# All layers by seven block products chained in one bank, with weight block sums formed on chip in every tile

**Trace summary.** One profiled execution on the slowest core, in us unless ns is written; L12 is line 12 of the kernel. 1 busy time (PEld: TensorE's weight loads), 2 busy tenths in 40 slices (PEclk: granted clock), 3 DMA queues, 4 the chain that ended last, 5 costly groups with the idle time before them and its releaser, 6 DMA issues.

```text
span 5013.1 us, 58213 instructions; the slowest of 8 cores (5008.1 to 5013.1 us)
## 1 busy us (share of the span) xinstructions
PE 4945.7 (99%) x23168; PEld 2261.9 (45%) x23168; DVE 1046.3 (21%) x1512; ACT 644.1 (13%) x1025; POOL 164.1 (3%) x164
## 2 busy tenths in 40 slices
PE   5999999999999999999999999999999999999999
PEld 2444444444444444444444444444444444444444
DVE  4532223322341000112034000021113400011101
ACT  0111110010111110000011111000001111100000
POOL 0000001100000000010000000010000000000000
PEclk9999999999999999999999999999999999999999
DMA  6777788885422222333432222223353222222325
GB/s 198 228 239 260 251 274 287 283 274 195 153 76 73 75 76 80 105 105 114 154 132 76 76 74 74 88 101 101 110 181 108 73 76 76 76 93 101 101 76 185
DMA packets 162840, 686.61 MB, mean 137 GB/s; under 512 B 18064, under 2 KB 18448, under 8 KB 140048
## 3 DMA queue, kind: packets, MB, share of 16 engines
q1 hardware_dynamic: 162576, 682.89, 41.3%
HBM read 556.99 MB, written 125.83 MB: 136 GB/s over the span
## 4 chain that ended last, share of the span: by engine, by line
PE 97%; DVE 1%; issue 1%; DMA 0%; POOL 0%; SPq 0%; DVEq 0%; POOLq 0%
PE ps L547 71%; PE ps L515 9%; PE ps L525 9%; PE ps L568 8%; PE pS L490 1%; DVE tmp L704 0%; PE pT L471 0%; PE pC L481 0%; PE pC L501 0%; DMA xr<-x 0%; DMA spks<-spk 0%; DVE xnb L607 0%; DVE bnx L595 0%; POOL rstd L767 0%; DVE bnx L596 0%
## 5 line engine op out<-in xcount | busy, mean ns | idle before, releaser
L547 PE MATMUL ps<-hbuf,ring 128*128 128x512 bf16 x8192 | 1798.6, 379 | 0.0
L547 PE MATMUL ps<-g1buf,ring 128*128 128x512 bf16 x8192 | 1777.2, 379 | 0.0
L547 PEld LDWEIGHTS ps<-g1buf,ring 128*128 128x128 bf16 x8192 | 800.9, 98 | 962.8
L547 PEld LDWEIGHTS ps<-hbuf,ring 128*128 128x128 bf16 x8192 | 805.0, 98 | 937.5
L515 PE MATMUL ps<-xnt,ring 128*128 128x512 bf16 x2048 | 485.1, 380 | 0.0
L525 PE MATMUL ps<-xnt,ring 128*128 128x512 bf16 x2048 | 483.8, 379 | 0.0
L568 PE MATMUL ps<-ring,hbuf 128*128 128x512 bf16 x2048 | 446.1, 379 | 2.0 <-DVE tmp L704 1.9
L755 ACT ACTIVATE hbuf<-ps,spks 128x512 bf16<-128x512 f32 x256 | 176.0, 688 | 1620.0 <-PE ps L547 1620.0
L642 DVE TENSOR_TENSOR sct<-pS,xbb 128x64 f32<-128x64 f32 x256 | 65.9, 257 | 1212.4 <-PE pS L490 1212.4
L515 PEld LDWEIGHTS ps<-xnt,ring 128*128 128x128 bf16 x2048 | 200.7, 98 | 242.9 <-issue 2.2
L740 ACT ACTIVATE th<-ps,s1h 128x512 f32<-128x512 f32 x256 | 175.9, 687 | 1042.6 <-PE ps L515 1042.6
(11 more groups left out here) (47 smaller groups left out, 637.5 us busy)
## 6 DMA issues: line engine op xcount, KB each, us to landing
ring<-h1b SPq DMA_DIRECT2D x192, 512.0 KB, 3.6
ring<-h2b SPq DMA_DIRECT2D x192, 512.0 KB, 3.9
stgx<-h2t SPq DMA_DIRECT2D x64, 1024.0 KB, 9.1
ring<-w3b SPq DMA_DIRECT2D x128, 512.0 KB, 4.2
stgx<-h1t SPq DMA_DIRECT2D x57, 1024.0 KB, 8.1
ring<-w12b SPq DMA_DIRECT2D x96, 512.0 KB, 3.2
stgg<-w12t SPq DMA_DIRECT2D x32, 1024.0 KB, 7.8
h1b<-ring SPq DMA_DIRECT2D x64, 512.0 KB, 9.2
```

What stands on the lines that cost most here:

```text
L547: i = e.matmul(ps[p][:], ring[v % NSLOT][:, (k % 16) * 128:(k % 16 + 1) * 128], src[:, k * T + f * HALF:k * T + (f + 1) * HALF], start=(k ...
```

**Starting point.**

| what | us |
|---|---|
| time, median of 3 executions (lowest, highest) | 5015.5 (5014.78, 5274.23) |
| the profiled execution's own time | 5014.64 |
| its span in the profile (slowest core; all cores 5008.1 to 5013.1) | 5013.1 |
| PE busy of the span | 4945.7 (99%) |
| DVE, ACT, POOL busy | 1046.3 (21%), 644.1 (13%), 164.1 (3%) |

**Task.**

```python
xn = layernorm(x)                                  # x: 16 x 2048 x 1024
state = tanh(state @ A.T + xn_t @ B.T)             # 128 states, along the sequence
attn = layernorm(states @ C.T + D * xn + xn) * gamma + beta
h = silu((xn @ w1.T) * s1) * ((xn @ w2.T) * s2)    # 1024 -> 4096
h = gelu((h @ h1.T) * sh1)                         # 4096 -> 4096
h = gelu((h @ h2.T) * sh2)                         # 4096 -> 4096
out = x + attn + (h @ w3.T) * s3                   # 4096 -> 1024
```

**Modification.** Each matrix product of the first and the two hidden layers, and the last layer of tiles 1 to 3, is cut into 2x2 blocks and done by seven block products in place of eight; the last layer of tile 0 keeps the eight. With weight blocks A and input blocks B the sums are S1 = A21 + A22, S2 = S1 - A11, S3 = A11 - A21, S4 = A12 - S2, and T1 = B12 - B11, T2 = B22 - T1, T3 = B22 - B12, T4 = B21 - T2. All sums are bf16, as the activations are. An output group is four blocks of 128 features by 512 rows. Its seven products go into three banks; the first of these takes five of them one after the other without being cleared, and ScalarE (`htake`) copies it out in between, where an output needs the value reached so far; VectorE adds the copies to banks (`hadd`). VectorE forms the T blocks (`pieces`) and the S blocks of each hidden weight group (`hsum`); in the first layer VectorE and GpSimd share the S blocks. For the last layer the S blocks are formed once, in tile 1, and stored. In tile 0 GpSimd issues the loads of the weights, which cast f32 to bf16 in the transfer straight into the ring, and the casts of VectorE are gone. Buffers lie in 11 slots of 16 KB per partition whose roles change by tile; the stage order and the background work (recurrence, branch, norm) stay. The core of the diff:

```diff
+POS = (("A11", "B11"), ("A12", "B21"), ("S2", "T2"), ("S3", "T3"), ("S1", "T1"), ("A22", "T4"), ("S4", "B22"))
+OPOS = (("A11", "B11", 0, 0), ("S2", "T2", 1, 0), ("S1", "T1", 1, 1), ("S4", "B22", 0, 1),
+        ("A12", "B21", 0, 0), ("S3", "T3", 1, 1), ("A22", "T4", 1, 0))
+QUAD = {"A11": (0, 0), "A21": (1, 0), "A22": (1, 1), "A12": (0, 1)}
...
-            elif s[0] == "hid":
-                p = (2 * m + f) % 4
...
-                for k in range(8 * q, 8 * q + 8):
...
-                    i = e.matmul(ps[p][:], ring[v % NSLOT][:, (k % 16) * 128:(k % 16 + 1) * 128],
-                                 src[:, k * T + f * HALF:k * T + (f + 1) * HALF], start=(k == 0), stop=(k == 31))
+    def tensor_engine(e):
+        def hidden(t, lay, m, pos):
+            x, y, z = banks(1 + lay, m)
+            u, w = POS[pos][1], POS[pos][0]
+            cur = RINGH[(t, lay, m)]
+            if pos == 0:
+                e.wait_ge(*loaded(t, cur["A11"], (lay, t, m, "A11")))
...
+            elif pos == 2:
+                e.wait_ge(a_h, n_ah(t, lay, m, "cp11"))
+                e.wait_ge(v_s, n_s(t, lay, m, 2))
...
+            elif pos == 4:
+                e.wait_ge(a_h, n_ah(t, lay, m, "cp21"))
+            elif pos == 5:
+                e.wait_ge(a_h, n_ah(t, lay, m, "cp22"))
+            else:
+                e.wait_ge(v_h, n_vh(t, lay, m, "add22"))
+                e.wait_ge(v_s, n_s(t, lay, m, 4))
+            out = (x, y, x, z, x, z, x)[pos]
+            rhs = operand(t, lay, u)
+            src = ring[cur[{"S3": "A21", "S4": "A12"}.get(w, w)]]
+            for c in range(16):
...
+                i = e.matmul(out[:], src[:, c * 128:(c + 1) * 128], chunks(rhs, c, c + 1),
+                             start=(c == 0 and pos in (0, 1, 3)), stop=(c == 15), skip_group_check=(pos != 1))
+            i.then_inc(p_h, 1)
...
+    def vector_engine(e):
+        def hsum(t, lay, m, k):
...
+                    e.wait_ge(p_h, n_h(t, pl, pm, 3))
+                e.tensor_tensor(r["S1"][:], r["A21"][:], r["A22"][:], op=OP.add).then_inc(v_s, 1)
+            elif k == 2:
+                e.wait_ge(*loaded(t, cur["A11"], (lay, t, m, "A11")))
+                e.wait_ge(v_s, n_s(t, lay, m, 1))
...
+                    e.wait_ge(p_h, n_h(t, pl, pm, 4))
+                e.tensor_tensor(r["S2"][:], r["S1"][:], r["A11"][:], op=OP.subtract).then_inc(v_s, 1)
+            elif k == 3:
+                if t == 0:
+                    h, n = stored((lay, 0, m, "A21"))
+                    e.wait_ge(h, n)
+                e.tensor_tensor(r["A21"][:], r["A11"][:], r["A21"][:], op=OP.subtract).then_inc(v_s, 1)
+            else:
+                e.wait_ge(*loaded(t, cur["A12"], (lay, t, m, "A12")))
+                e.wait_ge(p_h, n_h(t, lay, m, 1))
+                e.wait_ge(v_s, n_s(t, lay, m, 2))
+                if t == 0:
+                    h, n = stored((lay, 0, m, "A12"))
+                    e.wait_ge(h, n)
+                e.tensor_tensor(r["A12"][:], r["A12"][:], r["S2"][:], op=OP.subtract).then_inc(v_s, 1)
+        def hadd(t, lay, m, name, pos):
+            x, y, z = banks(1 + lay, m)
+            ps = {"add11": y, "add22": x, "add21": z}[name]
+            p = part[{"add11": 0, "add21": 1, "add22": 2}[name]]
+            e.wait_ge(p_h, n_h(t, lay, m, pos))
+            e.wait_ge(a_h, n_ah(t, lay, m, "cp" + name[3:]))
+            e.tensor_tensor(p[:], ps[:], p[:], op=OP.add).then_inc(v_h, 1)
...
+                    bg((t, 1 + lay, h + 1))
+                    hadd(t, lay, m, "add11", 1)
+                    hsum(t, lay, m, 4)
...
+                    bg((t, 1 + lay, h + 3))
+                    if n1[0] < 2:
+                        hsum(t, *n1, 1)
+                    bg((t, 1 + lay, h + 4))
+                    hadd(t, lay, m, "add22", 4)
+                    if n1[0] < 2:
+                        hsum(t, *n1, 2)
+                    if nxt:
+                        pieces(t, nxt, PIECES_H[6:7])
+                    bg((t, 1 + lay, h + 5))
+                    hadd(t, lay, m, "add21", 5)
+                    if n1[0] < 2:
+                        hsum(t, *n1, 3)
+                    if nxt:
+                        pieces(t, nxt, PIECES_H[7:8])
...
+    def scalar_engine(e):
+        def htake(t, lay, m, name, pos):
+            x, y, z = banks(1 + lay, m)
+            ps = {"cp11": x, "cp21": x, "cp22": z}[name]
+            e.wait_ge(p_h, n_h(t, lay, m, pos))
+            if lay == 0 and m == 0 and pos == 0:
+                e.wait_ge(v_w, n_vw(t, 15, "gate12"))
+            e.copy(part[{"cp11": 0, "cp21": 1, "cp22": 2}[name]][:], ps[:]).then_inc(a_h, 1)
...
+    def gpsimd_engine(e):
...
+            e.tensor_tensor(s1, a21, a22, op=OP.add).then_inc(g_sw, 1)
+            e.wait_ge(g_sw, n_sw(t, m, 1))
+            e.tensor_tensor(s2, s1, a11, op=OP.subtract).then_inc(g_sw, 1)
+            e.tensor_tensor(s3_, a11, a21, op=OP.subtract).then_inc(g_sw, 1)
+            e.wait_ge(g_sw, n_sw(t, m, 2))
+            e.tensor_tensor(s4, a12, s2, op=OP.subtract).then_inc(g_sw, 1)
...
+        def load_hid(lay, m, name):
+            s = RINGH[(0, lay, m)][name]
+            e.dma_start(ring[s][:], hid_d[lay][hid_unit(name, m)]).then_inc(w_cast[s], 16)
...
+                        if t == 0 and pos == 3 and n1[0] < 2:
+                            e.wait_ge(p_h, n_h(0, lay, m, 2))
+                            e.wait_ge(v_s, n_s(0, lay, m, 4))
+                            load_hid(*n1, "A22")
+                        elif t == 0 and pos == 4 and n1[0] < 2:
+                            e.wait_ge(p_h, n_h(0, lay, m, 3))
+                            h, n = stored((lay, 0, m, "A11"))
+                            e.wait_ge(h, n)
+                            load_hid(*n1, "A12")
+                        elif t == 0 and pos == 6 and n2[0] < 2:
+                            e.wait_ge(p_h, n_h(0, lay, m, 5))
+                            h, n = stored((lay, 0, m, "A22"))
+                            e.wait_ge(h, n)
+                            load_hid(*n2, "A11")
+                    if t == 0 and n2[0] < 2:
+                        e.wait_ge(p_h, n_h(0, lay, m, 6))
+                        load_hid(*n2, "A21")
```

More of the change, by code:

```diff
@@ L22 @@
 HIST = 64
[L23 to L30, removed]
-    for t in range(NT):
[L32 to L42, removed]
-    return out
@@ L46 @@
[L46 to L67, removed]
-        if t == 0:
[L69 to L192, removed]
@@ L195 @@
[L195 to L211, removed]
+NSCAN = NBURN + LCH
+POS = (("A11", "B11"), ("A12", "B21"), ("S2", "T2"), ("S3", "T3"), ("S1", "T1"), ("A22", "T4"), ("S4", "B22"))
+OPOS = (("A11", "B11", 0, 0), ("S2", "T2", 1, 0), ("S1", "T1", 1, 1), ("S4", "B22", 0, 1),
+        ("A12", "B21", 0, 0), ("S3", "T3", 1, 1), ("A22", "T4", 1, 0))
@@ new lines, with _roles @@
+QUAD = {"A11": (0, 0), "A21": (1, 0), "A22": (1, 1), "A12": (0, 1)}
+QNAMES = ("A11", "A21", "A22", "A12")
+def _roles():
+    out = [dict(zip("abcdefghijk", range(11)))]
+    for _ in range(1, NT):
+        o = out[-1]
+        out.append(dict(zip("abcdefghijk", (o[c] for c in "gdehjcbafki"))))
+    return out
+ROLE = _roles()
+OPERAND = ({"B11": "a", "B12": "b", "B21": "c", "B22": "d", "T1": "e", "T2": "f", "T3": "b", "T4": "g"},
+           {"B11": "h", "B12": "i", "B21": "j", "B22": "k", "T1": "a", "T2": "c", "T3": "i", "T4": "f"},
+           {"B11": "b", "B12": "e", "B21": "g", "B22": "d", "T1": "h", "T2": "j", "T3": "e", "T4": "c"})
@@ new lines, in _tcounts, with add, groups, pairs @@
+def _tcounts():
+    n, out = 0, {}
+    def add(key, pieces):
+        nonlocal n
+        for name, lo, hi in pieces:
+            n += 1
+            out[key + (name, lo)] = n
+    add((0, "x"), PIECES_X)
+    for t in range(NT):
+        add((t, 0), PIECES_1)
+        add((t, 1), PIECES_H)
+        if t:
+            add((t, 2), PIECES_H)
+        if t + 1 < NT:
+            add((t + 1, "x"), PIECES_X)
+    return out
+TC = _tcounts()
+def groups(t):
+    return 4 if t == 0 else 7
+def pairs(t):
+    return 4 if t == 0 else 2
@@ new lines, in n_units, with _ring @@
+def n_units(t):
+    return groups(t) * pairs(t) * 2
+def _ring():
+    order = list(range(6))
+    first, hid, last = [], {}, []
+    for t in range(NT):
+        w = [order[k % 6] for k in range(32)]
+        first.append(w)
+        cur = dict(zip(("A11", "A21", "A22", "A12", "S1", "S2"), w[26:32]))
+        x, y = 6, 7
+        for g in range(32):
+            hid[(t, g // 16, g % 16)] = cur
+            nxt = {"A11": x, "A21": y, "A22": cur["S2"], "A12": cur["A11"], "S1": cur["A21"], "S2": cur["S1"]}
+            free = (x, y, cur["S2"], cur["A11"], cur["A21"], cur["S1"], cur["A22"], cur["A12"])
+            x, y = cur["A22"], cur["A12"]
+            cur = nxt
+        order = [s for s in free if s < 6]
+        last.append([order[k % 6] for k in range(n_units(t))])
+        k = n_units(t) % 6
+        order = order[k:] + order[:k]
+    return first, hid, last
```

(212 more changed lines are left out.)

1273 lines of the change are left out of this document (821 added, 452 removed).

**Forecast.** The prediction took the kernel before to be bound by matmuls almost everywhere (PE busy 4945.7 of 5013.1 us). It summed 4425 + 50 (layer changes and start) + 110 (tile 0's hidden blocks) = 4585 us, range 4460 to 4780.

**After the run.** New time over old: 0.9243, so faster.

The ratio of the changed kernel to the one before is 0.9243, 95% interval [0.9203, 0.9283]: faster. The profiled execution took 4631.39 us against 5014.64 before, its span 4629.5 us.

What follows compares the result with a forecast made beforehand.

Steps and rivals of the forecast that it cites:

- a floor of 4425 us: Whole kernel: 2752 fewer big matmuls at 0.2135 us each take 588 us off the 5013 us before.
- The sums and additions are hidden: Hidden layers: VectorE's additions and weight sums take 7 to 13 us of each block's 24 us of matmuls, so can be hidden.
- Two to five us on each of tile 0's 32 hidden blocks, about 110 us: Tile 0's hidden layers: A22's late load, its sum and the PSUM addition delay the seventh product, about 110 us in all.
- Layer changes 5 us each, 40 in all, and the start 10: At layer changes, where input sums come in a burst, 5 us lost each, 40 in all; at the kernel's start 10.
- The strongest rival: Tile 0's hidden layers: GpSimd's casting loads at half rate double their 900 us, whole about 5350 us; chance of slower 0.04.

**Why the prediction was right, and where it was off.**

The main cause: seven block products in place of eight take 2752 of 22528 big matmuls away, and TensorE's matmuls are nearly the whole span. I priced them at 0.2135 us each, 588 us in all, which gives a floor of 4425 us. The kernel before with as many matmuls left out and nothing else changed took 4432.69 us against 5015, with a clock near full. That step is right to 8 us. (A second run of it took 4490.35 us at a lower clock.) The measured 4631 us is this floor and about 200 us of the change's own losses; I had put 160 on them and said 4585. That the sum came so near is in part luck: I had 19 us too much on tile 0's hidden layers and 30 too much on the start, which gives 20 back where I gave it 10, and both stand against 90 us too little on the other layers.

"The sums and additions are hidden": right but for 5 us a tile. VectorE's busy time doubled, from 1046 to 2127 us, yet the hidden layers of tiles 2 and 3, which have every sum, took 791.9 and 791.7 us, beside 791.5 and 784.5 in the old kernel with an eighth of its matmuls left out. In each of the two TensorE waits once, 5.0 us, at the recurrence's first step, which stands on VectorE behind a burst of weight and input sums. A weight sum of 2048 bf16 columns took 1225 ns. By the Trainium skill's "VectorE: DVE Perf Modes", section "The perf-mode tier table", a tensor_tensor on bf16 in SBUF runs at twice the base rate, 1224 ns for that size; the trace agrees.

"Two to five us on each of tile 0's 32 hidden blocks, about 110 us": the size was near (91 over the old kernel with as many matmuls, 85 over tile 2), the mechanism too narrow, so the size is partly luck. I took the late load of A22, its sum, and the addition behind it as enough, in every block. The trace has that load in every block, but losses only where the recurrence or the branch runs: 28 and 37 us idle there, 0.4 and 0.5 us in the stretches without. With both left out, tile 0 was 12 us over tile 2 in place of 85, at the same loads. Putting the addition ahead of the sum gave 33 us back in tile 0, so the order that I named is about a third of it. For the rest the trace shows in-order queues that wait for each other, in two forms. Where the recurrence runs, its addition stands on VectorE behind the sum that waits for the load, and TensorE stops at the recurrence's next matmul: of the 28 us, 22.7 are waits for such steps. Where the branch runs, a store of weights on SyncE stands behind the branch's result on VectorE, a sum has to wait for the store since it overwrites what the store reads, and GpSimd's next load comes after that; one such chain ends in the longest stall, 10.9 us. No run changed these places alone, so the share of each form is not measured.

"Layer changes 5 us each, 40 in all, and the start 10": this is the step that failed. The last layers took 77 us more than the same matmuls in the old kernel, the first layers 30, the hidden layers of tiles 1 to 3 another 23, and the start was 20 us shorter. The burst of sums that I looked at did cost 5.0 to 5.4 us, but at one change of each tile and not at two. I did not look at what the last layer must wait for. Its first weights are loaded only when the last hidden matmul has ended, and TensorE waited 29 us for such loads in the four last layers. The transposes of the next tile's norm stand in TensorE's queue before the rows are there: 7.6, 7.4 and 7.7 us in tiles 0 to 2, and starting that norm 7 us later took 27 us off the three last layers. I also left out the clock: PE is busy 62 us longer than in the old kernel with as many matmuls, 34 of them in the last layers, where the granted clock was 0.93 to 0.95. The first layers' 30 us are 25 us of waits for ScalarE's copies (12 of them, at most 2.9 us each) and 6 us of longer busy time, most of it in tile 0 at a clock of 0.98; why the copies come late was not tried. At the start TensorE waited 34.6 us for normalised rows, and 54.8 in the old kernel with fewer matmuls. ScalarE makes them there now and VectorE did before; whether that is the reason was not tried.

The strongest rival, casting loads at half the rate of plain ones, which would have doubled tile 0's hidden layers, did not come: they landed in 8.0 us where the plain ones had taken 9.1.

**What to carry to other kernels.**

Where matmuls are 99% of the span, as here, fewer of them paid in full as far as everything added found room in the pauses of other engines. What is given back is found stage by stage, against a copy of the old kernel with the same number of matmuls left out. The same background work went with 5 us of TensorE's waits in tile 2, where VectorE waited at most 6.3 us for a load and there were no stores of weights, and with 73 of 85 us lost in tile 0, where it waited up to 14.0 us and stores stood in the queues too. So try to put waits for loads and stores behind steps that others need, and look at every tile after it: the one such swap tried here gave 33 us in tile 0 and cost 10 us in each of tiles 2 and 3. Load the first weights of a stage before the stage ahead of it ends, and keep its first steps from standing in TensorE's queue before their data is there.

**What the runs showed of the hardware.**

A pause can cost more than itself. In the first layer of tile 0, stretches of 25 us with 2.9 us of pause had a mean granted clock of 0.93 (a mean over time at 2.4 and at 1.2 GHz); in tile 1's, stretches with 1.8 us kept 1.00. That is no rule for one pause: from 400 to 425 us there were 3.6 us of pause, nearly all in one, at 1.00. Windows of the changed kernel, PE alone (columns: busy us and count, clock, DMA share, GB/s):

```profile
150.00:175.00 25.00, 22.12 (x96) 0.93 0.54 124
...
400.00:425.00 25.00, 21.42 (x103) 1.00 0.69 151
...
825.00:850.00 25.00, 14.10 (x59) 0.80 0.69 157
...
1375.00:1400.00 25.00, 23.20 (x109) 1.00 0.24 85
```

The old kernel with fewer matmuls moved 320 GB/s in tile 0 at a DMA share of 0.99 with TensorE never stopping; the changed one showed a share of 0.84 at 181 GB/s (525 to 697 us). The 181 count a casting load with what it writes; 16.64 MB of the 31.13 MB moved there were such writes, and with their reads of twice the size in their place it is 278 GB/s, 47.8 MB in 172 us, an estimate.

Casting loads land as fast as plain ones here, but they take more of the DMA engines. In tile 0's hidden layers (267 to 1138 us; queue, packets, MB, share of the 16 engines):

```profile
q0 software_dynamic: 18325, 72.97, 54.2%
q1 hardware_dynamic: 20650, 75.22, 22.9%
```

The first is GpSimd's queue, with the casting loads, the second SyncE's, with the plain transfers. Per byte written the first took 2.4 times as much of the engines' time; counted by the f32 bytes that it read, 1.2 times.
